# Attention in two halves, with the quantised layers of batches 0 and 1 stepped through the second half

**Trace summary.** How to read it: one execution, slowest core, us unless ns; L and a number is a source line. 1 busy time by engine, 2 the same in 40 slices (tenths; PEclk the granted TensorE clock), 3 DMA queues, 4 the chain that set the end, 5 groups by cost and what they waited for, 6 DMA issues and landing times.

```text
span 2170.7 us, 28158 instructions
## 1 busy us (share of the span) xinstructions
PE 2026.1 (93%) x9913; PEld 1675.3 (77%) x9920; DVE 1215.8 (56%) x2650; ACT 750.6 (35%) x1645; POOL 550.9 (25%) x820
## 2 busy tenths in 40 slices
PE   7699999999999999934698999999999999999998
PEld 6578888888888888733587877778877888888886
DVE  5567777777777777788553344534355322222224
ACT  4344444444444444433432232323323222212221
POOL 1211122211111222011321343134312333223330
PEclk9899999999999999967799999999999999999999
DMA  5100000000000000030202210221102110111101
GB/s 178 41 25 14 13 14 12 13 12 13 12 13 12 25 0 1 1 116 0 88 1 78 78 68 10 68 69 59 50 19 97 59 58 2 56 58 58 58 0 39
DMA packets 63940, 86.32 MB, mean 40 GB/s; under 512 B 16128, under 2 KB 28288, under 8 KB 63872
## 3 DMA queue, kind: packets, MB, share of 16 engines
q1 hardware_dynamic: 50560, 82.27, 11.0%
q10 hardware_dynamic: 13312, 3.15, 0.8%
HBM read 78.07 MB, written 4.19 MB: 38 GB/s over the span
## 4 chain that ended last, share of the span: by engine, by line
PE 41%; DVE 6%; POOL 2%; ACT 1%; issue 1%; ACTq 0%; DMA 0%; SPq 0%; POOLq 0%; DVEq 0%
PE ring_bank L88 13%; PE ring_bank L90 13%; PE ring_bank L89 13%; DVE ring_bank L1837 1%; POOL lo_gate L1894 1%; POOL lo_up L1894 1%; DVE late_amax L1663 1%; DVE h_lo L1839 1%; ACT h_hi L1637 1%; POOL lo_down L1894 1%; PE side_bank L1465 1%; PE side_bank L1415 0%; DVE xt_lo L1759 0%; POOL late_w L1905 0%; DVE late_rowmax L1668 0%
## 5 line engine op out<-in xcount | busy, mean ns | idle before, releaser
L1894 POOL TENSOR_TENSOR lo_gate<-raw_gate,hi_gate 128x128 fp32r<-128x128 f32 x256 | 118.3, 462 | 687.0 <-ACT hi_gate L1550 666.3
L1837 DVE TENSOR_TENSOR ring_bank<-ring_bank,silu 128x512 f32<-128x512 f32 x128 | 89.3, 698 | 360.9 <-ACT silu L1635 360.8
L1635 ACT ACTIVATE silu<-ring_bank 128x512 f32<-128x512 f32 x128 | 76.5, 598 | 511.7 <-PE ring_bank L90 489.3
L88 PE MATMUL ring_bank<-hi_down,h_hi 128*128 128x512 f32 x512 | 201.4, 393 | 11.2 <-DVE h_lo L1839 11.2
L88 PE MATMUL ring_bank<-xt_hi,hi_gate 128*128 128x512 f32 x512 | 203.7, 398 | 0.0
L1847 DVE SCALAR_TENSOR_TENSOR res<-ring_bank,weight,res 128x512 f32<-128x512 f32 x128 | 91.4, 748 | 199.7 <-PE ring_bank L90 199.7
L89 PE MATMUL ring_bank<-lo_down,h_hi 128*128 128x512 f32 x512 | 200.5, 392 | 0.0
L90 PE MATMUL ring_bank<-hi_down,h_lo 128*128 128x512 f32 x512 | 200.4, 391 | 0.0
L90 PE MATMUL ring_bank<-xt_hi,lo_gate 128*128 128x512 f32 x512 | 199.8, 390 | 0.0
L89 PE MATMUL ring_bank<-xt_lo,hi_gate 128*128 128x512 f32 x512 | 199.7, 390 | 0.0
L90 PE MATMUL ring_bank<-xt_hi,lo_up 128*128 128x512 f32 x512 | 199.2, 389 | 0.0
(11 more groups left out here) (334 smaller groups left out, 4875.8 us busy)
## 6 DMA issues: line engine op xcount, KB each, us to landing
raw_gate<-in_w_g SPq DMA_DIRECT2D x16, 1024.0 KB, 5.3
raw_up<-in_w_u SPq DMA_DIRECT2D x16, 1024.0 KB, 7.4
raw_down<-in_w_d SPq DMA_DIRECT2D x16, 1024.0 KB, 5.3
res<-in_x SPq DMA_DIRECT2D x4, 1024.0 KB, 7.8
raw_o<-in_w_o_t SPq DMA_DIRECT2D x8, 512.0 KB, 3.9
out_y<-res SPq DMA_DIRECT2D x8, 512.0 KB, 5.5
x_t<-in_x_t SPq DMA_DIRECT2D x3, 1024.0 KB, 5.5
raw_q<-in_wq_nope SPq DMA_DIRECT2D x8, 384.0 KB, 3.2
```

Of the source, the lines that this page charges most:

```text
L88: nc.tensor.matmul(out, w_hi, x_hi, start=start, stop=False)
L1635: nc.scalar.activation(silu[:], gate[f][:], ACT.Silu).then_inc(silu_ready, 1)
L1837: nc.vector.tensor_tensor(up[f][:], up[f][:], silu[:], ALU.mult).then_inc(h_ready, 1)
L1894: nc.gpsimd.tensor_tensor(w_lo[which][:, k, part], raw[which][:, k, part], w_hi[which][:, k, part].bitcast(F32), ALU.subtract).then_inc(w_ ...
```

**Starting point.**

| | before |
|---|---|
| time, median of 3 | 2173.39 us (2171.56 to 2173.48) |
| profiled execution: time, span | 2172.53 us, 2170.7 us |
| PE busy | 2026.1 us (93%) |
| DVE busy | 1215.8 us (56%) |
| ACT busy | 750.6 us (35%) |
| POOL busy | 550.9 us (25%) |

**Computes.**

```python
x = _layernorm(x + attn(x, ...))            # 16 heads, causal, low-rank queries, keys and values
x = _layernorm(x + xattn(x, guw, dw))       # per batch: two int8 SmoothQuant linears
x = _layernorm(x + ffn(x, Wg, Wu, Wd, ...)) # 8 experts, all of them computed, weighted by a router

def _smooth_quant_linear(x, w):
    s = jnp.sqrt(max(amax_columns(x), EPS) / max(amax_columns(w), EPS))
    xs, ws = x / s, w * s
    x_scale, w_scale = row_amax(xs) / QMAX, row_amax(ws) / QMAX
    x_q, w_q = clip(round(xs / x_scale)), clip(round(ws / w_scale))
    return x_q @ w_q.T * x_scale * w_scale.T
# xattn of a batch: h = linear(x, guw); linear(silu(gate) * up, dw)
```

**Modification.** The attention runs over batches 0 and 1 for all 8 pairs, then over batches 2 and 3 for all 8 pairs. The folded weights of a pair are computed in the first half, written to memory on the device and read back in the second by transfers that POOL issues. The quantised layers of batches 0 and 1 lose their stage; they are cut into pieces that stand in six slots of every double step of the second half (batch 1 starts 5 double steps after batch 0), in the space that the inputs of batches 0 and 1 had. Their operands are turned by transposing transfers instead of by PE. The layernorm of batches 2 and 3 moves into the start of the expert stage, where the first expert's weights are now loaded too, ahead of the router's. In the expert stage the transposing transfers move from ACT's queue to SP's.

```diff
-    NS = 2 * B
+    HB = B // 2
+    NS = 2 * HB
+    BOTH = 2 * NP
+    STRIDE = 5
...
+        kept_wq = nc.dram_tensor("kept_wq", [NP, P, 4 * KQ * KL], F32, kind="Internal").ap()
+        kept_wr = nc.dram_tensor("kept_wr", [NP, P, 2 * KQ * P], F32, kind="Internal").ap()
+        kept_wo = nc.dram_tensor("kept_wo", [NP, P, 4 * D], F32, kind="Internal").ap()
...
+        def smooth_slots(p, s, slot):
+            if not second(p):
+                return
+            n = 6 * (HB * (p - NP) + s // 2) + slot
+            for u in range(HB):
+                if n >= 6 * STRIDE * u:
+                    yield u, divmod(n - 6 * STRIDE * u, 6)
...
         def over_pairs(engine, pair):
-            pair(0, True, False)
+            pair(0)
             with engine.Fori(1, NP - 1) as p:
-                pair(p, False, False)
-            pair(NP - 1, False, True)
+                pair(p)
+            for p in range(NP - 1, BOTH):
+                pair(p)
...
+            def turn_rows(u, i, operand):
+                sp.wait_ge(z.clamped[i], 2 * u + operand + 1)
+                for t in range(QB):
+                    ...
+                    sp.dma_start(dst, src, transpose=True).then_inc(z.turned[i], 16)
...
+            def smooth(p, s, slot):                      # PE
+                for u, at in smooth_slots(p, s, slot):
+                    bank, free = (outp, out_free) if slot in (X1, X2, X3) else (front, front_free)
+                    if at == (1, X2):
+                        pe.wait_ge(*free[0])
+                        pe.wait_ge(z.amax_w[0], u + 1)
+                        tops(bank, u, 0, 1)
+                        free[0] = (z.top_read[0], 2 * u + 1)
...
+                    elif at in ((5, X3), (5, Y1), (5, Y2), (6, X1)):
+                        t = ((5, X3), (5, Y1), (5, Y2), (6, X1)).index(at)
+                        pe.wait_ge(*free[0])
+                        product(bank, u, 0, t)
+                        free[0] = (z.qout_read[0], QB * u + t + 1)
...
+            for p in range(NP, BOTH):                    # POOL
+                fetch_rope(p)
+                fetch_query(p, 0)
+                fetch_query(p, 1)
+                rope(HB * p)
+                fetch_outputs(p)
+                for b in range(HB):
+                    if b:
+                        rope(HB * p + 1)
+                    ds = HB * (p - NP) + b
+                    for u in range(HB):
+                        if ds - STRIDE * u == 2:
+                            scale_weights(u, 0)
+                        elif ds - STRIDE * u == 7:
+                            scale_weights(u, 1)
...
+            for i in range(3):                           # SP, expert stage
+                sp.dma_start(raw[i][:], views[i][0]).then_inc(w_in[i], 16)
             sp.dma_start(wr[:], io["w_router"].rearrange("(k p) e -> p k e", p=P)).then_inc(router_in, 16)
...
-        first_quant_phase(nc, g, io)
         golden_phase(nc, g, io)
```

More of the change, by code:

```diff
@@ L462, in attention_phase, with second @@
         block = stack.enter_context(nc.Block())
[L466 to L471, removed]
-                uses.append(("query", s + 1))
[L473 to L476, removed]
-            return uses
-        def front_index(s, last):
-            return 4 + sum(len(front_uses(i, False)) for i in range(s))
+        def second(p):
+            return isinstance(p, int) and p >= NP
@@ new lines, in of_half, with before, front_uses @@
+        def of_half(p, b):
+            return b + HB if second(p) else b
+        def before(p, s):
+            return (p, s - 1) if s else (p - 1, NS - 1)
+        def front_uses(p, s):
+            uses = []
+            final = isinstance(p, int) and p == BOTH - 1 and s == NS - 1
+            if s % 2 and not final:
+                uses.append(("rope", s // 2 + 1))
+            if not final:
+                uses.append(("query", s + 1))
+            if not second(p):
+                if s in (1, 2):
+                    uses.append(("outw", s - 1))
+                if s in (2, 3) and not (isinstance(p, int) and p == NP - 1):
+                    uses.append(("wq", s - 2))
+            return uses
@@ new lines, in front_index, with place @@
+        def front_index(p, s):
+            per_pair = 10
+            if not second(p):
+                return 4 + per_pair * p + (0, 1, 4, 7 - (isinstance(p, int) and p == NP - 1))[s]
+            return 4 + per_pair * NP - 2 + 6 * (p - NP) + (0, 1, 3, 4)[s]
+        def place(p, kind, a):
+            if kind == "wq":
+                return p + 1, kind, a
+            if (kind == "rope" and a == HB) or (kind == "query" and a == NS):
+                return p + 1, kind, 0
+            return p, kind, a
@@ L487, in _, with last_products @@
+        def last_products(u):
+            return {(11 - u, at): t for t, at in enumerate((X2, X3, Y1, Y2))}
         @block.sync
@@ L511, in _ @@
         @block.tensor
         def _(pe):
[L513 to L521, removed]
+            front_free, out_free = [None], [None]
@@ L522, in front_one @@
+            def front_one(p, kind, a, bank=None):
+                if bank is None:
+                    pe.wait_ge(*front_free[0])
+                    front_free[0] = {"wq": (wq_ready, 2 * p + a + 1), "outw": (wo_ready, 2 * p + a + 1),
+                                     "rope": (rope_read, HB * p + a + 1), "query": (q_ready, NS * p + a + 1)}[kind]
+                    bank = front
                 if kind == "wq":
@@ L524, in front_one @@
                     for c in range(KQ):
-                        last = nc.tensor.matmul(front[:, c * KL:(c + 1) * KL], raw_q[:, a, c * P:(c + 1) * P],
+                        last = nc.tensor.matmul(bank[:, c * KL:(c + 1) * KL], raw_q[:, a, c * P:(c + 1) * P],
                                                 raw_k[:, a, :], start=True, stop=True)
@@ L528, in front_one @@
                     pe.wait_ge(outw_in, (p + 1) * 32)
[L529 to L533, removed]
-                    for c in range(KQ):
[L535 to L544, removed]
+                    last = nc.tensor.matmul(bank[:], raw_v[:, a, :], raw_o[:, a, :], start=True, stop=True)
+                else:
+                    h, b = (None, a) if kind == "rope" else (a % 2, a // 2)
+                    if b == 0 and second(p):
+                        if kind == "rope":
+                            pe.wait_ge(wr_back, 16 * (p - NP + 1))
+                        else:
+                            pe.wait_ge(wq_back[h], 16 * (p - NP + 1))
+                    elif b == 0:
+                        if kind == "rope":
+                            pe.wait_ge(wr_ready, p + 1)
+                        else:
+                            pe.wait_ge(wq_ready, 2 * p + h + 1)
+                    for c in range(KQ):
+                        at = slice((of_half(p, b) * KQ + c) * S, (of_half(p, b) * KQ + c + 1) * S)
+                        w_hi, w_lo = ((wr[:, 0, c, :], wr[:, 1, c, :]) if kind == "rope" else
+                                      (wq[:, h, 0, c, :], wq[:, h, 1, c, :]))
+                        last = split_matmul(nc, bank[:], w_hi, w_lo, g.qn_hi[:, at], g.qn_lo[:, at],
@@ new lines, in spread, with tops @@
+            def spread(out, column, n):
+                for k in range(n):
+                    last = nc.tensor.transpose(out[:, k * P:(k + 1) * P], column[:, k:k + 1].to_broadcast([P, P]),
+                                               g.ident[:])
+                return last
+            def tops(bank, u, i, operand):
+                data = amax_2[:, operand, :] if i else amax[:, operand, :]
+                for k in range(CHUNKS[i]):
+                    at = operand * i * INNER + k * P
+                    last = nc.tensor.transpose(bank[:, at:at + P], data[:, k * P:(k + 1) * P], g.ident[:])
+                last.then_inc(z.top_mm[i], 1)
@@ L619, in pair @@
+            def pair(p):
                 for s in range(NS):
                     j = NS * p + s
[L621 to L624, removed]
+                    back = not (isinstance(p, int) and p == 0 and s == 0)
+                    uses = [place(p, *u) for u in front_uses(p, s)]
+                    pp, ss = before(p, s)
+                    if s == 0 and not second(p):
+                        front_free[0] = (wq_ready, 2 * p + 2)
@@ L633, in pair @@
                         rest = 1
                     else:
-                        n = B * p + s // 2 - 1
-                        out = not (first and s == 1)
+                        n = HB * p + s // 2 - 1
+                        out = not (isinstance(p, int) and p == 0 and s == 1)
                         rest = 0
@@ L668, in front_one @@
                     act.wait_ge(front_mm, index + 1)
-                    nc.scalar.activation(wo_hi[:, a, :], front[:], ACT.Copy).then_inc(outw_hi, 1)
+                    if not (isinstance(p, int) and p == 0):
+                        act.wait_ge(wo_kept, 16 * p)
```

(212 more changed lines are left out.)

825 lines of the change are left out of this document (418 added, 407 removed).

**After the run.** Change in run time: +4.1%.

The kernel with the change takes 2259.13 us (median of 4, 2258.65 to 2266.28) against 2172.49 us beside it: 1.0407 times as long, 95% interval 1.0394 to 1.0420. The forecast was 2134 us and faster, so both the size and the direction were wrong.

A forecast was written before the change was run, and what follows sets the result against it. PE was taken to bound the attention and DVE the stage behind it. 2173 - 117 (stage removed) + 20 (PE work back) + 40 (attention stalls) + 18 (expert stage) = 2134 us, range 2105 to 2168.

The forecast's parts named there:

- The change removes 116.90 us: Stage behind the attention, bounded by DVE (busy 101.96 us): its whole 116.90 us goes.
- PE's work comes back as 20 us: Inside the attention: the removed stage's products and small transposes return to PE, taken as 20 us; turning operands goes to transfers.
- 25 us of stalls, since over the whole half DVE's 385 us fit into 413: Second half of attention: DVE's work fits PE's time overall, but PE waits in double steps with both batches, 25 us.
- 8 us where POOL scales weights ahead of fetching: Attention: stalls of 8 us where POOL scales weights before fetching the next pair's.
- 7 us in the first half: First half of attention: stalls of 7 us because the front bank's uses come closer together.
- 15 us for the weights that load in the expert stage, 3 for the layernorm: Expert stage: three 1 MB transfers ahead of the router's delay it some 15 us; layernorm of batches 2 and 3 adds 3.
- The way that the prediction named for a slower end: Second half becomes DVE's chain: 3 us or more in each of 32 steps, 20 us late read-backs, 2185 us; slower 0.10.

**Why the prediction was wrong.**

- The main cause of the outcome: the pieces stand in the fixed order of every engine, and many of them make PE wait in the middle of the attention, after which its clock falls. With every piece of the quantised layers and the layernorm ahead of them left out, and the transfer that returns the output weights put behind the second rotation of the queries in POOL's queue (below: with the fetch moved), the second half takes 403.4 us; with the pieces put back it takes 533.9, with the fetch also where the change had put it 579.5. So the pieces cost 130.5 us and the place of the fetch 45.6 us, where the stage that they replace had cost 108.6 us.
- "The change removes 116.90 us": right in kind. From the last projection to the expert stage 108.6 us became 1.9.
- "PE's work comes back as 20 us": near. With the fetch moved, the lines of the pieces' matmuls are busy for 6.97, 3.61 and 14.07 us, 24.7 in all. PE's busy time in the half grows by 52.5 us with the pieces (399.08 to 451.58); the other 28 us are, by this difference, the attention's own matmuls at a lower clock.
- "25 us of stalls, since over the whole half DVE's 385 us fit into 413": this step failed. The sum of DVE was near (400.76 us measured, 384.96 with the fetch moved, and it did fit), but a sum doesn't say when an engine is wanted. The prediction said itself that the order is fixed and PE will wait, and gave it 25 us, and 8 more for POOL; PE idled for 114.8 us of the second half, against 4.3 without pieces and with the fetch moved. Of the 110.5 us between, 38.0 are the waits behind the fetch. Cutting DVE's pieces to 8 columns took 63 us of work away and gave back only 35 us of time; the same cut with the fetch moved gave 47.5 us. With the fetch moved and the cut PE still waited 18.1 us for additions that came late on DVE, and ahead of the five longest of these waits, 15.5 us together, DVE itself had been waiting for ACT, which ran a piece ahead of its copy of the turned probabilities (in one step 3.4 us of rounding, and 3.05 us of PE's wait). PE also waited 10.4 us for factors, 8.7 us for a returned weight and 4.4 us for transposed rows. No run took ACT's pieces out alone, so what they cost in time is not shown.
- The clock was left out of the sum: this term was put at nothing. In the second half PE's granted clock had a mean of 0.90 of the 2.4 GHz level, with stretches at the 1.2 GHz level behind PE's waits (behind the wait of 5.39 us that ended at 841.64 it was 0.50 until 847.0); with no pieces and the fetch moved it was 1.00. An estimate of the price: 464.66 us of busy time, less 399.08 for the attention alone and 24.7 for the pieces' matmuls, leave 41 us. So the 176.1 us that the second half takes beyond the 403.4 are about 25 us of matmuls, 110 of waits and 41 of clock, where the prediction had 20, 33 and nothing.
- "8 us where POOL scales weights ahead of fetching": right, 7.6 us in one wait. But it missed the larger case of POOL's order: the fetch of the output weights waits for a projection, and the rotation of the next queries stood behind it in all eight pairs. Moving that one fetch gave 45 us.
- "7 us in the first half": too low. It is 21.7 us longer: 10.4 us of waits for the front bank, seven times 1.5 us, and 12 us more of PE work, since the folded weights of all pairs now fall there. Most of those 12 us are moved from the second half, which without pieces and with the fetch moved is 10.8 us shorter than before.
- "15 us for the weights that load in the expert stage, 3 for the layernorm": too high. The stage is 7.7 us longer: DVE waits 11.95 us for the router's values instead of 3.09, 8.9 us more and not 15, and the first expert matmul comes 22.5 us into the stage instead of 13.95.
- The way that the prediction named for a slower end, DVE's pieces holding up the softmax, was of the right kind but named only one engine: POOL and ACT held up PE too. Its price was also added up wrongly. Three us in each of 32 steps and 20 us of late read-backs are 116 us, which on top of 2134 give 2250 us and not 2185. That 2250 lies near the measured 2259 is luck: late read-backs cost 7.6 us, and the clock is not in it.

The lines of the kernel after behind the points on the expert stage and on the first half: the start of its expert stage in the timeline, and PE's wait for the front bank in its first half.

```profile
1128.68 0.18 DVE L2142 CAST router_parts<-router 128x32 fp32r<-128x32 f32 x1 [11.95 <-DMA temperature<-in_temperature]
...
1139.10 0.48 PE L94 MATMUL ring_bank<-xt_hi,hi_gate 128*128 128x512 f32 x1
```

```profile
PE front_bank L659 <- DVE wo L1049: 10.4, 7, 1.5
```

**What to carry to other kernels.**

Free time of an engine, added up over a stage, is no room for work if the order on the engine is fixed: ask for each inserted piece what stands behind it and when that is wanted, on every engine it touches. A wait put into a queue delays all that stands behind it, so a transfer that waits for a late event belongs behind the work that is due early. Where PE was the full engine, price each new wait at more than its length, since its clock fell afterwards: here eight waits of 4 us, 32.0 us in all, made the same matmuls 15.4 us longer.

**What the runs showed of the hardware.**

In the second step of a pair of the kernel after, two scalings of the probabilities on DVE, of 384 and 512 columns, took 1.46 and 1.51 us while POOL's rotation ran beside them; with the fetch of the output weights moved their means over the half were 0.42 and 0.48 us. The 512-column one over all 32 steps of the second half, in the two runs without pieces: with the output weights fetched ahead of the rotation, and fetched behind it, so that the rotation no longer meets this scaling:

```profile
L1062 DVE TENSOR_SCALAR probs<-probs,row_inv 128x512 f32<-128x512 f32 x32 | 22.5, 704 | 0.0
```

```profile
L1062 DVE TENSOR_SCALAR probs<-probs,row_inv 128x512 f32<-128x512 f32 x32 | 15.3, 477 | 0.0
```

The Trainium skill ("SBUF — State Buffer", Who interferes with whom) says that a DVE operation in a two-port mode and a GpSimd operation exclude each other for a whole instruction. The runs agree with it, by 7.2 us over the half (22.5 against 15.3). The meeting moved and did not vanish: with the fetch behind the rotation the 128-column scaling became longer (15.3 us against 12.8), and all four sizes together took 55.0 us against 68.0. Which mode the scaling ran in no row shows.
